# Attention and mixture of experts on one core: the loop over sequences written out in a straight line

### What does this kernel compute?

```python
xn = _layernorm(x)                                    # x: (32, 256, 128)
# attention
q, k, v = (heads(xn @ W.T + b) for W, b in ((Wq, bq), (Wk, bk), (Wv, bv)))
scores = jnp.where(causal, jnp.einsum('bhqd,bhkd->bhqk', q, k) / math.sqrt(8), -jnp.inf)
attn = jax.nn.softmax(scores, axis=-1)
attn_out = merge(jnp.einsum('bhqk,bhkd->bhqd', attn, v)) @ Wo.T + bo
# experts
top_val, top_idx = jax.lax.top_k(jnp.einsum('btd,ed->bte', xn, gate_w), 2)
top_w = jax.nn.softmax(top_val, axis=-1)
y_all = jnp.einsum('btd,edm->btem', xn, We)
moe = jnp.sum(jnp.take_along_axis(y_all, top_idx[..., None], axis=2) * top_w[..., None], axis=2)
return x + attn_out + moe
```

### What was edited?

The loop is gone on all five engines. Slots 0 to 33 are written out one after the other with the same functions, in the same order and with the same waits; all wait values and addresses are constants.

```diff
         LOOP0 = 4
-        LOOPS = (NSEQ - 2 - LOOP0) // NB
 
-        def over_slots(eng_fori, slot, between=None):
+        def over_slots(slot, between=None):
 
-            for s in range(LOOP0):
+            for s in range(NSEQ + 2):
                 slot(Seq(0, s), s)
-                if between:
+                if between and s < LOOP0:
                     between(s)
-            with eng_fori(0, LOOPS) as i:
-                for u in range(NB):
-                    slot(Seq(i, LOOP0 + u), LOOP0 + u)
-            for s in range(LOOP0 + NB * LOOPS, NSEQ + 2):
-                slot(Seq(0, s), s)
...
-            over_slots(sp.Fori, slot)
+            over_slots(slot)
...
-            over_slots(pool.Fori, slot)
+            over_slots(slot)
...
-            over_slots(act.Fori, slot, between)
+            over_slots(slot, between)
...
-            over_slots(dve.Fori, slot, between)
+            over_slots(slot, between)
...
-            over_slots(pe.Fori, slot, between=None)
+            over_slots(slot, between=None)
```

### What did one profiled run look like?

How to read it: one execution, slowest core, us unless ns; L and a number is a source line. 1 busy time by engine, 2 the same in 40 slices (tenths; PEclk the granted TensorE clock), 3 DMA queues, 4 the chain that set the end, 5 groups by cost and what they waited for, 6 DMA issues and landing times.

```text
span 582.3 us, 19332 instructions
## 1 busy us (share of the span) xinstructions
PE 499.8 (86%) x6274; PEld 408.2 (70%) x6274; DVE 426.1 (73%) x1108; ACT 403.3 (69%) x1063; POOL 349.0 (60%) x563
## 2 busy tenths in 40 slices
PE   2373779999969997799959999599977999999996
PEld 1252657888858886688847888588865888887873
DVE  3684848888848887488856888388873888887841
ACT  3424847888848886388855887478873888787774
POOL 6532455677747777177754777267771777775442
PEclk9965869999979999699988999699996999999999
DMA  4655072565635556065653656256560565555000
GB/s 113 164 126 131 25 184 81 138 144 137 151 93 138 147 137 149 24 144 142 148 121 82 146 131 160 59 135 149 137 150 18 144 145 144 135 126 133 12 12 19
DMA packets 64072, 68.06 MB, mean 117 GB/s; under 512 B 6752, under 2 KB 59104, under 8 KB 59104
## 3 DMA queue, kind: packets, MB, share of 16 engines
q1 hardware_dynamic: 63968, 66.68, 47.2%
HBM read 44.90 MB, written 21.23 MB: 114 GB/s over the span
## 4 chain that ended last, share of the span: by engine, by line
PE 74%; issue 8%; DMA 6%; ACT 4%; DVE 4%; SPq 2%; POOL 1%; ACTq 0%; POOLq 0%; DVEq 0%
PE m L811 18%; PE oT_ps L879 15%; PE scoreT_ps L855 10%; PE score_ps L835 10%; PE scoreT_ps L860 6%; PE score_ps L829 5%; DMA qstack<-mT 4%; PE m L919 3%; PE m L962 2%; PE m L980 2%; PE m L894 2%; DVE negmax L612 1%; ACT upper L526 1%; ACT kstack L569 1%; PE m L987 1%
## 5 line engine op out<-in xcount | busy, mean ns | idle before, releaser
L612 DVE TENSOR_REDUCE negmax<-score_ps 128x2 f32<-128x512 f32 (+1 forms) x384 | 251.1, 678 | 99.1 <-PE score_ps L835 70.1
L481 ACT ACTIVATE probs<-scoreT_ps 128x512 f32<-128x512 f32 x384 | 218.7, 603 | 115.9 <-PE scoreT_ps L860 64.7
L835 PE MATMUL score_ps<-kstack,qstack 72*128 72x128 bf16 (+1 forms) x1024 | 107.8, 228 | 19.4 <-issue 9.8
L385 POOL TENSOR_TENSOR fours<-lower,upper 128x512 f32<-128x512 f32 x64 | 81.8, 1277 | 58.6 <-ACT upper L526 58.6
L855 PE MATMUL scoreT_ps<-qstack,kstack 123*128 123x128 bf16 (+1 forms) x1024 | 105.0, 226 | 12.2 <-DMA qstack<-mT 9.8
L811 PE MATMUL m<-we_hl,xnT_hl 128*128 128x512 f32 x384 | 114.7, 421 | 0.0
L879 PE MATMUL oT_ps<-probs,vaug 128*32 128x256 f32 (+1 forms) x2048 | 99.5, 336 | 0.0
L835 PEld LDWEIGHTS score_ps<-kstack,qstack 72*128 72x128 bf16 (+1 forms) x1024 | 74.3, 102 | 23.5 <-DVE negmax L612 11.9
L855 PEld LDWEIGHTS scoreT_ps<-qstack,kstack 123*128 123x128 bf16 (+1 forms) x1024 | 72.1, 101 | 26.1 <-issue 17.1
L526 ACT ACTIVATE upper<-m,weight 128x128 f32<-128x128 f32 x256 | 73.3, 377 | 10.7 <-PE m L811 10.7
L879 PEld LDWEIGHTS oT_ps<-probs,vaug 128*32 128x32 f32 x2048 | 58.4, 112 | 30.7 <-issue 3.2
(11 more groups left out here) (79 smaller groups left out, 679.2 us busy)
## 6 DMA issues: line engine op xcount, KB each, us to landing
kstack<-scratch SPq DMA_DIRECT2D x96, 192.0 KB
scratch<-parts SPq DMA_DIRECT2D x64, 192.0 KB, 2.2
qstack<-scratch SPq DMA_DIRECT2D x64, 192.0 KB
qstack<-scratch SPq DMA_DIRECT2D x32, 256.0 KB
x_sb<-in_x SPq DMA_DIRECT2D x32, 128.0 KB, 2.2
scratch<-parts SPq DMA_DIRECT2D x32, 128.0 KB, 1.9
out<-out_sb SPq DMA_DIRECT2D x32, 128.0 KB, 3.5
qstack<-mT SPq DMA_DIRECT2D x64, 8.0 KB, 2.2
```

Of the source, the lines that this page charges most:

```text
L385: g.tensor_tensor(fours[:, :, q, :], lower[:, :, q, :], upper[:, :, q, :], ALU.add).then_inc(pool_sum, 1)
L481: a.activation(o, i, ACT.Exp, scale=SCALE).then_inc(act_exp, 1)
L612: v.tensor_reduce(o, score_ps[n % 2][:].rearrange("p (h k) -> p h k", h=w), axis=AX.X, op=ALU.max, negate=True).then_inc(dve_max, 1)
L835: ins = tn.matmul(ps[:, c * S + q * P:c * S + (q + 1) * P], qs[0:top, h, P:S], ks[0:top, h, q * P:(q + 1) * P], start=True, stop=True)
```

### How long did it take before?

| | |
|---|---|
| time, median of 3 runs | 585.92 us (581.36 to 588.80) |
| profiled execution: its own time, its span | 584.07 us, 582.3 us |
| mean granted TensorE clock | 0.925 of full speed |
| busy share: TensorE, VectorE, ScalarE, GpSimd | 86%, 73%, 69%, 60% |
| instructions recorded | 19332 |
| data moved by DMA | 68.06 MB, 117 GB/s |
| of that, instruction queues q8 and q14 | 1.05 MB and 0.33 MB |
| chain that ended last | TensorE 74%, "issue" 8%, DMA 6%, ScalarE 4%, VectorE 4% |

### What was expected?

The prediction took TensorE to set the pace, except at five loop returns. Five returns at 9.3 us make 46.5 us; 585.9 - 46.5 = 539.4 us, taken as 538 us, between 528 and 551 us.

### Did it help?

Run time went down by 7.9%.

| | before | straight code |
|---|---|---|
| time, median of 4 runs | 583.64 us (577.76 to 588.80) | 535.47 us (534.34 to 536.84) |
| ratio, 95% interval | | 0.921 (0.912 to 0.929) |
| profiled execution: its own time, its span | 584.07, 582.3 us | 535.46, 533.7 us |
| mean granted TensorE clock | 0.925 | 0.961 |
| instructions recorded | 19332 | 17265 |

The kernel became 48.2 us faster. The straight code was run in the first round only, so its differences to the experiments are across rounds.

What follows compares the result with a forecast made beforehand.

Steps and rivals of the forecast that it cites:

- The five stretches of waiting are the returns: Slot loop: TensorE's ten waits for "issue" between 109 and 500 us, 32.8 us in all, are five returns of six iterations.
- A return costs more than its stall, 9.3 us: Loop returns, priced from the stretches at 162 and 228 us: five at 9.3 us make 46.5 us.
- a second reading: SyncE's arithmetic for L329, slots 4 to 27: 16.6 us a slot, 14.6 us without the 46.5 us.
- The stall was taken for the consequence of jumping: At each loop return every engine jumps back and stands until its instructions are there; written out, engines never jump.
- Straight code brings no new stall and fetches no more: Written-out slots: no new stall expected; 1.38 MB of instructions taken as the body fetched anew every iteration.
- way to a slower kernel: Straight-line instructions come late through busy DMA queues, 2 us in each of 24 slots, ending near 590 us; slower: chance 0.02.
- The register arithmetic is off the path: Loop slots: the register arithmetic that falls away is off the path.
- the steady stretch may close up a little: Steady stretch after the gaps: may close up a little, so 538 us was taken instead of 539.4 us.

### Why was the prediction right?

**The cause of the gain.** Before the change TensorE fetched its loop body anew in every iteration, nine packets of 16 KB, and at each of the five returns to the top it stood 6.6 us until instructions had come (ten waits, 32.8 us). Written out, nothing stands: the kernel took 535.5 us, 48.2 less. A loop whose body isn't fetched again does nearly as well: with the jump back announced at the top of each iteration the kernel took 538.3 us, and with the body placed at the start of a block of 256 instructions 540.4 us; in both no packet of instructions moved from 185 to 440 us, a stretch with four of the five returns. With TensorE's body placed 128 instructions later (192 instead of 64 into a block of 256), and nothing else changed, the kernel took 577.4 instead of 541.2 us, with 36 packets of 16 KB on TensorE's instruction queue in that stretch where there had been none.

**Why the body didn't stay.** TensorE's body of some 1680 instructions touches seven blocks of 256 when it begins at instruction 0 or 64 of a block (64 + 1680 = 1744, under 1792) and eight from instruction 192. With eight touched, nine blocks were fetched per iteration: one more than it needs. The kernel before fetched nine as well, from which I take it that its body touches eight; no run shows where it begins. A reading that fits all runs, an estimate from the counts (seven blocks touched and none fetched, eight touched from instruction 192 and nine fetched), is that one block behind the end of the body is fetched too, and that eight blocks are kept, so the ninth drives out the head just before it is wanted. The announced jump would then work by leaving out the ninth. What is shown is the fetching and its absence; that the kept number is eight, and what the announcement does inside, is inferred, and the limit itself rests on one pair of placements, 64 and 192: no body of another length was run against it. A jump over a long way back is not dear by itself: three of the loops here jumped to a head six or more blocks back (some 1680 instructions), fetched nothing from 185 to 440 us, and took 538.3, 540.4 and 541.2 us, 3 to 6 us over the straight code for five returns.

**The five stretches of waiting are the returns.** The prediction took ten unexplained waits of TensorE, 32.8 us, for the five returns of six iterations. Right: with a body of twice the length, and so two returns, there were four such waits and the kernel took 557.9 us; in straight code there were none.

**A return costs more than its stall, 9.3 us.** Measured 48.2 / 5 = 9.6 us, or 9.2 by all 24 runs of the kernel before. The split of the loop's 47 us: TensorE idle 32.4 us longer, and busy 14.6 us longer with the same matmuls at a mean granted clock of 0.94 instead of 1.00. After the first return the clock was at 0.50 of full speed in 168 to 172 us and back at 1.00 only from 176 us. The prediction took its price from the stretches round two returns, which by its rate lost 8.3 and 10.3 us (16 less 7.7, 24 less 13.7), 9.3 on average; their granted clock was 0.79. The other three returns of the kernel before lie here (start and end, length, busy us and instructions of TensorE, its weight loads, VectorE, ScalarE and GpSimd, granted clock, DMA share, GB/s):

```profile
296.00:322.00 26.00, 18.66 (x204) 15.43 (x205) 14.38 (x37) 13.26 (x37) 11.59 (x19) 0.80 0.37 91
360.00:384.00 24.00, 17.83 (x205) 14.46 (x199) 12.97 (x35) 12.44 (x34) 10.30 (x16) 0.79 0.34 83
430.00:452.00 22.00, 15.14 (x151) 12.11 (x152) 10.57 (x30) 9.75 (x27) 8.24 (x13) 0.77 0.31 75
```

At the 13.6 matmuls per us of the straight slots (4655 in 342 us) the five lost 8.1, 10.0, 11.0, 8.9 and 10.9 us, 49.0 in all. So the method holds, and the two returns it was applied to were a little cheaper than the mean. The split of the slot's time, 16.6 us with and 14.6 us without the returns, which the prediction gave as a second reading, was no independent one: it takes off the same 46.5 us.

**The stall was taken for the consequence of jumping.** The prediction said that every engine jumps back and then stands until its instructions are there again, as if one followed from the other. This step was too broad, though it cost the number nothing: with no fetching in the loop the same five jumps cost almost nothing (538.3 us against 535.5). It also spoke of every engine, and that was wrong. With TensorE alone in straight code the kernel took 558.2 us, since ScalarE then stood for "issue" (17.7 us in five waits), 4.5 us a return; VectorE and GpSimd had no such wait. And the five packets of 8 KB that the second instruction queue moved in an iteration hold 640 instructions (128 each, by the straight code), fewer than the 800 or so in the bodies of the four other engines. With TensorE's body fetched and the others' not, a return cost about 7 us over the loop without fetching. Both together cost 9.2 to 9.6 us, less than the sum of some 11.5, which fits stalls that overlap. With only TensorE's list written out, half of the gain was reached.

**Straight code brings no new stall and fetches no more.** The prediction took 1.38 MB of instructions as a sign that every body is fetched anew; for TensorE it is. The forecast was right: in 108 to 450 us TensorE was busy 341.3 of 342 us at the full clock, and the whole kernel moved 85 packets and 1.11 MB of instructions against 104 and 1.38 MB. The prediction's way to a slower kernel, instructions that come late through busy DMA queues, didn't show in any wait, with the DMA engines 59% busy.

**The register arithmetic is off the path.** Right: with the jump back announced, the loop with all its arithmetic ran from its first to its last load of slots 4 to 27 in 332.6 us (110.2 to 442.8), the straight code in 332.1. The 2.9 us between the two times arise after that, where in the loop kernel ScalarE, VectorE and GpSimd have single waits of 1 to 2 us for "issue" that the straight code doesn't have.

**Slots of 14.6 us.** Measured 14.44 us, some 3 us less over 24 slots. The prediction had set its 538 us a little under the sum because "the steady stretch may close up a little". The time did come out lower, but not by that: from 384 to 430 us the kernel before starts 641 matmuls and the straight code 638. What came on top is that a return cost a little more than 9.3 us.

### What carries over to other kernels?

Where a loop's returns show as waits for "issue" on the engine that sets the pace, followed by a stretch of lowered TensorE clock (here 6.6 us a return, and a clock of 0.50 after the first), look at the instruction queues in one iteration before anything else. In this case packets there went with a body that didn't stay and a stall at each return; where there were none, the loop came within 3 to 6 us of straight code. The cures that worked are straight code, an announced jump back, and a better placed body; a shorter body should do as well by the reading above, but wasn't run. The cure has to reach every engine whose body is fetched again, as ScalarE's stall lay hidden behind TensorE's. A longer body is no such cure for all: with eight slots in it the returns were fewer, but each cost 11.2 us, and GpSimd, which hadn't stood before, stood 6.7 us at each. What a return costs is its stall plus what the lowered clock takes back after it, here two thirds and one third (32.4 and 14.6 of 47 us).

### What did the runs show of the hardware?

A shift of 128 instructions in the placement of a loop body moved the time of a kernel with identical instructions from 541.2 to 577.4 us. A loop whose body isn't fetched again shows no cost for its returns: with the jump back announced, from 185 to 440 us, with four returns on each of five engines, not one packet of instructions moved and TensorE has no wait in the profile's list. Entering a loop placed at a block's start cost a single wait of 4.9 us on VectorE, and here the announced jump back was the cheaper of the two (538.3 against 540.4 us). A fetch needs little of the DMA engines: nine packets of 16 KB and five of 8 KB took 1.3% of them over an iteration, and TensorE stood for 6.6 us nevertheless. The kernels that fetch their body anew also vary more: 24 runs of the kernel before spread over 2.8% of their time and ten with TensorE's body at 192 over 2.1%, against 0.5% or less in four runs each of the straight code and of the loops without fetching.
